# An attention kernel in which VectorE takes another query head's cosine product, two output additions sooner

### What does this kernel compute?

```python
q = _dequant_matmul(hidden_states, qw_q, scales_q).reshape(b, s, NH, HD).transpose(0, 2, 1, 3)
k = _dequant_matmul(hidden_states, qw_k, scales_k).reshape(b, s, NKV, HD).transpose(0, 2, 1, 3)
v = _dequant_matmul(hidden_states, qw_v, scales_v).reshape(b, s, NKV, HD).transpose(0, 2, 1, 3)
q = _apply_rope(q, cos, sin)      # x * cos + _rotate_half(x) * sin
k = _apply_rope(k, cos, sin)
...
scores = jnp.einsum('bhqd,bhkd->bhqk', q, k) / math.sqrt(HD)
...
attn = jax.nn.softmax(scores.astype(jnp.float32), axis=-1).astype(q.dtype)
ctx = jnp.einsum('bhqk,bhkd->bhqd', attn, v)
...
return _dequant_matmul(ctx, qw_o, scales_o)
```

### Which lines change?

VectorE multiplies head 1 by the cosines instead of head 3, and does so between additions 7 and 8 instead of between 9 and 10. GpSimd takes the cosine product of head 3 in its place; its order was cos 0, sin 0, cos 1, sin 1, cos 2, sin 2, sin 3, and is now cos 0, sin 0, sin 1, cos 2, sin 2, cos 3, sin 3. The waits of the sine products follow. Number and size of the operations on each engine stay.

```diff
-POOL_COSINES = 3
+DVE_HEAD = 1
...
                 if n == 0:
                     pool.wait_ge(q_cos_dve, h + 1)
-                elif h >= POOL_COSINES:
-                    pool.wait_ge(q_cos_dve, REP + (REP - POOL_COSINES) * (n - 1) + h - POOL_COSINES + 1)
+                elif h == DVE_HEAD:
+                    pool.wait_ge(q_cos_dve, REP + n)
                 else:
-                    pool.wait_ge(q_cos, POOL_COSINES * (n - 1) + h + 1)
+                    pool.wait_ge(q_cos, (REP - 1) * (n - 1) + h + (h < DVE_HEAD))
                 nc.gpsimd.tensor_tensor(head(sin_q, h), head(sin_q, h), minus_sine, ALU.mult).then_inc(q_sin, 1)
...
                 for h in range(REP):
-                    if h < POOL_COSINES:
+                    if h != DVE_HEAD:
                         cosine_q(n + 1, h)
                     sine_q(n + 1, h)
...
                 turn_probs(n)
-                add(6, 7, 8)
+                add(6, 7)
                 if n + 1 < STEPS:
-                    add(9)
-                    for h in range(POOL_COSINES, REP):
-                        cosine_q(n + 1, h)
-                    add(10, 11, 12, 13, 14, 15)
+                    cosine_q(n + 1, DVE_HEAD)
+                add(8)
+                if n + 1 < STEPS:
+                    add(9, 10, 11, 12, 13, 14, 15)
                     context_lo(n)
```

### What did one profiled run look like?

How to read it: one execution, slowest core, us unless ns; L and a number is a source line. 1 busy time by engine, 2 the same in 40 slices (tenths; PEclk the granted TensorE clock), 3 DMA queues, 4 the chain that set the end, 5 groups by cost and what they waited for, 6 DMA issues and landing times.

```text
span 958.9 us, 18209 instructions
## 1 busy us (share of the span) xinstructions
PE 903.1 (94%) x6779; PEld 680.2 (71%) x6779; DVE 692.4 (72%) x1016; ACT 654.2 (68%) x1088; POOL 584.8 (61%) x476
## 2 busy tenths in 40 slices
PE   6998799999999999999999999999999998789997
PEld 2335477777777777777777777777777776557776
DVE  1643378898879888987888888888878988653332
ACT  2338677877887787778877777777788786344441
POOL 0304777787687777777777777777777666411221
PEclk9998999999999999999999999999999999999999
DMA  8861121212121213112121212021211104002222
GB/s 318 345 256 33 23 67 24 78 34 67 23 77 34 68 33 89 37 53 68 44 67 24 78 34 67 23 78 34 68 33 24 23 23 135 37 23 66 87 87 66
DMA packets 34115, 68.29 MB, mean 71 GB/s; under 512 B 4929, under 2 KB 14153, under 8 KB 30578
## 3 DMA queue, kind: packets, MB, share of 16 engines
q1 hardware_dynamic: 34034, 67.22, 22.8%
HBM read 46.23 MB, written 4.19 MB: 53 GB/s over the span
## 4 chain that ended last, share of the span: by engine, by line
PE 80%; issue 8%; DVE 6%; POOL 3%; ACT 2%; DMA 1%; SPq 0%; DVEq 0%; ACTq 0%; POOLq 0%
PE bank L1056 16%; PE bank L1057 15%; PE bank L1099 11%; PE bank L1100 10%; PE bank L985 6%; PE bank L1029 5%; DVE acc L882 4%; PE bank L991 4%; PE bank L1110 4%; PE bank L1123 3%; PE bank L1125 3%; PE bank L1236 1%; POOL work L374 1%; DVE work L835 1%; PE bank L1193 1%
## 5 line engine op out<-in xcount | busy, mean ns | idle before, releaser
L882 DVE SCALAR_TENSOR_TENSOR acc<-bank,wo_scale,acc 128x512 f32<-128x512 f32 x512 | 368.7, 740 | 75.1 <-PE bank L1100 74.3
L543 ACT ACTIVATE bank<-bank,scale 128x512 f32<-128x512 f32 x384 | 237.7, 661 | 48.7 <-PE bank L1057 39.7
L1056 PE MATMUL bank<-hT_hi,w 128*128 128x512 f32 x640 | 263.2, 411 | 7.7 <-ACT bank L558 6.3
L1057 PE MATMUL bank<-hT_lo,w 128*128 128x512 f32 x640 | 253.4, 396 | 0.0
L1099 PE MATMUL bank<-ctx_hi,wo 128*128 128x512 f32 x512 | 208.5, 407 | 24.6 <-DVE acc L882 21.1
L1100 PE MATMUL bank<-ctx_lo,wo 128*128 128x512 f32 x512 | 200.6, 392 | 0.0
L374 POOL TENSOR_TENSOR work<-work,con 128x512 f32<-128x512 f32 x128 | 173.6, 1367 | 7.3
L1056 PEld LDWEIGHTS bank<-hT_hi,w 128*128 128x128 f32 x640 | 122.0, 191 | 51.0 <-ACT bank L558 16.0
L364 POOL TENSOR_TENSOR work<-work,con 128x512 f32<-128x512 f32 x93 | 120.7, 1298 | 50.9 <-ACT work L551 50.9
L1099 PEld LDWEIGHTS bank<-ctx_hi,wo 128*128 128x128 f32 x512 | 96.1, 188 | 69.8 <-DVE acc L882 39.3
L1057 PEld LDWEIGHTS bank<-hT_lo,w 128*128 128x128 f32 x640 | 122.3, 191 | 21.4
(11 more groups left out here) (114 smaller groups left out, 1246.7 us busy)
## 6 DMA issues: line engine op xcount, KB each, us to landing
acc<-in_x_taps SPq DMA_DIRECT2D x12, 1040.0 KB, 7.4
w<-in_qw SPq DMA_DIRECT2D x48, 256.0 KB, 4.2
wo_land<-in_wo SPq DMA_DIRECT2D x8, 1024.0 KB, 5.1
work<-plain_k SPq DMA_DIRECT2D x64, 128.0 KB, 2.3
work<-work SPq DMA_DIRECT2D x64, 128.0 KB, 2.3
work<-in_x_taps SPq DMA_DIRECT2D x4, 1040.0 KB, 5.6
work<-in_x SPq DMA_DIRECT2D x8, 512.0 KB, 3.6
out_x<-acc SPq DMA_DIRECT2D x16, 256.0 KB, 2.7
```

The costliest lines, as they stand in the source:

```text
L543: nc.scalar.activation(q_bank[h][:, :], q_bank[h][:, :], ACT.Copy, scale=scale_of(n // BLOCKS, C_Q + h, kt)).then_inc(q_scaled, 1)
L882: nc.vector.scalar_tensor_tensor(out=at, in0=(s_bank, v_bank)[k % 2][:, :], scalar=wo_scale[:, bass.ds(g * PARTS + KT * h + k, 1)], in1=at ...
L1056: nc.tensor.matmul(dst[:, :], at, hi, start=kt == 0, stop=False, skip_group_check=kt > 0)
L1057: return nc.tensor.matmul(dst[:, :], at, lo, start=False, stop=True, skip_group_check=kt > 0)
```

### How long did it take before?

| | |
|---|---|
| median of 3 executions | 961.55 us (960.86 to 962.04) |
| the profiled execution, its own time | 960.71 us |
| its span in the trace | 958.9 us |
| TensorE busy | 903.1 us, 94% |
| VectorE busy | 692.4 us, 72% |
| ScalarE busy | 654.2 us, 68% |
| GpSimd busy | 584.8 us, 61% |
| granted TensorE clock, mean | 0.987 of full speed |
| matmul L1099 waiting for VectorE's addition L882 | 21.1 us in 42 waits |

### Faster or slower?

Faster: a run takes 1.4% less time than it did.

The changed kernel takes 947.62 us (median of 6, 946.5 to 951.2), the kernel before 961.38 us beside it: a ratio of 0.9864, with a 95% interval of 0.9845 to 0.9884. That is 13.8 us less, where the prediction had 5.8 us less. The profiled execution has a span of 945.1 us, where the kernel before had 958.9 us.

A forecast was written before the change was run, and what follows sets the result against it. TensorE was taken to set the pace of the attention steps, held by VectorE where the change acts. A gain of 0.69 - 0.44 = 0.25 us in 23 steps made 5.8 us less, 955.8 us, range 952.5 to 960.0 us.

The forecast's parts named there:

- The old wait: Between additions 9 and 10, VectorE's product of head 3 delays addition 10 and so output unit 12, costing 0.69 us a step.
- The start at the new place: Ahead of addition 8, the product starts at about 501.38, once ScalarE has delivered head 1 (by 501.32).
- The length at the new place: Ahead of addition 8, the product holds VectorE for 1.31 us as before, so output unit 10 starts 0.44 us late.
- GpSimd's slack: GpSimd's last product ends at 509.95 and the scores start at 510.67, so the 0.25 us gain fits between.
- The steps that turn `wo`: In 7 of 30 steps VectorE also turns `wo` and is busy nearly without a gap; no gain expected there.
- The other side: Product late or longer at its new place, unit 10 waits 0.9 us: 4.8 us more, 966.4 us; chance of slower 0.07.

### Why the direction was right and the size wrong

**The main cause.** The kernel became 13.8 us faster mainly because at its new place VectorE's cosine product lasts 0.97 us instead of 1.39 us, so that the output units of TensorE no longer wait for the additions around it. It is shorter because GpSimd's running instruction has only 0.42 us to go when it starts, and not 0.84: in the traces of this case every product that started more than 0.05 us after the beginning and more than 0.1 us before the end of a GpSimd instruction, 131 in all, ended 0.55 us behind that instruction, whatever its own length (0.97, 1.39, 1.44, 1.49, 1.77 us). With GpSimd idle at the old place, the same product took 0.68 us in two kernels. In one of them nothing on VectorE had been moved (GpSimd left out one cosine product and waited for VectorE's), and ordinary steps (no part of the weights `wo` turned to floats, nor in the step before) fell from 22.79 to 22.08 us. About 1.2 of the 13.8 us are not the product's: the first step with output units ran its first 4.8 us at a mean granted clock of 0.91 in the kernel before and of 1.00 in the changed one, and was that much shorter by its output unit 3, ahead of the product.

**The old wait: right, the size roughly.** The prediction read that the product held up addition 10, and with it output unit 12, by 0.69 us in a step. In the changed kernel unit 12 follows the matmul before it at 0.24 us: the wait is gone. The 0.69 us were read in a step behind a `wo` step. In an ordinary step unit 12 started 0.84 us behind the matmul before it and not 0.92, so the wait was 0.61 us; but the next matmul also follows sooner now (0.23 us behind it, where it was 0.34), and up to the context matmuls an ordinary step is 0.77 us shorter.

**The start at the new place: right.** The product was to start as soon as ScalarE has delivered head 1, 1.73 us after the pair of additions before it; it starts 1.70 us after.

**The length at the new place: the step that failed.** The prediction carried over the 1.31 us for which the product held the engine at the old place, and worked out from it a new wait of 0.44 us for output unit 10. It held the engine for 0.89 us, and unit 10 did not wait at all (0.22 us behind the matmul before it). So an ordinary step gained 0.65 us, from 22.79 to 22.14 us, and not 0.25 us. That the length was no constant could be read in the trace of the kernel before: in its first step a product that started 0.71 us into a GpSimd instruction took 1.11 us, and its last one, started together with a GpSimd instruction, took 0.68 us, while GpSimd's took 1.83 instead of 1.29 us. With the product one addition later, it began 0.35 us into a GpSimd instruction and took 1.49 us; ordinary steps went to 22.48 us, and the wait for the additions was back.

**GpSimd's slack: right as far as it went.** The prediction said that 0.25 us would fit into the time between GpSimd's last product and the scores. The actual gain did not fit quite: from the start of the context matmuls to the scores it is 1.24 us where it was 1.11 us, and 0.13 us goes back in a step, in a wait of 0.26 us of the weight load for GpSimd. For an ordinary step that closes the sum: 0.77 - 0.13 = 0.64, beside the 0.65 us measured.

**The steps that turn `wo`: wrong.** The seven steps in which VectorE also turns the weights `wo` to floats were to stay as they were. They grew from 23.79 to 24.25 us, by the same mechanism: behind a conversion of `wo` the product starts 0.13 us after a GpSimd product has begun and lasts 1.77 us, and output unit 10 waits 1.16 us. With the change undone in those seven steps alone they took 23.92 us, ordinary ones stayed at 22.13 us, and the kernel took 944.37 us (ratio to the kernel before 0.9836, interval 0.9801 to 0.9871, which overlaps that of the full change, 0.9845 to 0.9884).

**The new head and GpSimd's order by themselves: nothing.** With head 1 on VectorE but its product at the old place, the kernel took 962.05 us (ratio 1.0011, interval 0.9992 to 1.003): GpSimd then stood idle for 1.18 us in a step, and the scores waited 0.80 us for it. The gain needs the place; the head matters in that head 1 is there at that time, while ScalarE has delivered heads 2 and 3 only by 493.54, 1.61 us after the product's start at 491.93. Head 3 at the new place was not tried.

**The other side: not met.** The way to slower was a product that lasts longer at its new place, with 0.9 us of waiting for unit 10. In the `wo` steps just that came about, with a wait of 1.16 us, but seven times only.

The Trainium skill, "SBUF — State Buffer", section "Who interferes with whom", puts it that a VectorE instruction with two SBUF inputs reads its second one through an interface that it shares with GpSimd. The runs agree: 0.68 us with GpSimd idle, up to 1.77 us with it busy. The steps behind the `wo` steps gained 0.85 us and not 0.65 us for two reasons that the traces show: their old wait was longer (unit 12 started 0.92 us behind the matmul before it, not 0.84), and the `wo` step ahead of them ends without the scores' new wait (1.10 us from the context matmuls to the scores in both kernels), so that no 0.13 us is handed on to them. What stays open: why the product ends 0.55 us and not 0.68 us behind GpSimd's, and why the clock was lower for longer in the first step of the kernel before.

### What carries over to other kernels?

The duration of a VectorE instruction that reads two SBUF tiles is no constant while GpSimd works: before moving one, look at how it varies in the trace (here 0.68 to 1.45 us for one shape) and at where GpSimd stands in its own instruction at the new start. Place it just ahead of the end of a GpSimd instruction. A point at which GpSimd waits anyway should serve too, but here GpSimd had to be made to wait, and that was repaid only where it also had a product less to do. Where steps differ, as those that turn `wo` do here, read the new place in each kind of step.

### What did the runs show of the hardware that I had not expected?

- A VectorE product (128 x 512, f32, both inputs in SBUF) that starts while a GpSimd product runs ends 0.55 us after it: at 0.97, 1.39, 1.44, 1.49 and 1.77 us of length, in all 131 cases in which it started more than 0.05 us after GpSimd's began and more than 0.1 us before its end. Alone it takes 0.68 us, and so it does when GpSimd's has only 0.04 us to go.
- The blocking goes both ways. A GpSimd product that comes up while VectorE's is going on takes 1.60 instead of 1.29 us, and one that starts 0.01 us ahead of VectorE's took 1.83 us while VectorE's took 0.68 us. Near the start of each of the six traces the two also start together (within 0.03 us, GpSimd's never second), with 0.68 us for VectorE and 1.81 to 1.85 us for GpSimd.
- VectorE's additions with one input in PSUM (L882) show nothing of this: the mean is 740 ns in both kernels and 741 ns where GpSimd was kept idle during the product, and none takes longer than 0.76 us.
- VectorE's conversion of `wo` (one input, int32 in SBUF to fp32r in SBUF, L889) is held as well: one that starts while a GpSimd product of two SBUF tiles runs, with more than 0.15 us to go, ends 0.28 to 0.29 us behind it (123 times in the six traces, lengths 0.73 to 1.50 us). Alone it takes 0.42 us.
